# Two-layer adaLN transformer on one core: PSUM as six single banks given to any step, and products on a constant in TensorE's early gaps

## The chip, the core and the metric

One core of a Trainium2 chip runs the whole program. The metric is the device time of one execution in microseconds (us). The kernel before took 738.96 us (median of three runs, 737.72 to 743.27). The profiled execution took 738.34 us, and its trace spans 736.6 us.

Names of engines in the rows: PE is TensorE's matmul, PEld its weight load, DVE is VectorE, ACT is ScalarE, POOL is GpSimd, SP is SyncE, which issues all DMAs (SPq in the rows).

## What is computed

Four batches of 512 tokens with 128 channels go through two layers. Each layer is attention and then a mixture of experts, both behind a layer norm that is scaled and shifted per batch, and both added back with a gate:

```
for each layer:
    sa, ca, ga, sb, cb, gb = (silu(c) @ wmod) split in six; ga, gb pushed away from zero
    h = layernorm(x) * (1 + ca) + sa
    x = x + ga * attention(h)
    h = layernorm(x) * (1 + cb) + sb
    x = x + gb * experts(h)
```

Attention has 16 heads of 8 channels. In layer 0 a query sees the keys at a distance of up to 256 tokens; in layer 1 eight windows of 64 tokens overlap by half. Each row of scores goes through a softmax with its maximum taken away. The experts are eight of width 256, with the two best per token weighed by a softmax (layer 0 adds a ninth that all tokens use): `(silu(h @ w1) * (h @ w3)) * weight @ w2`, all in float32 accuracy.

## The kernel before

**Jobs and steps.** A job is one layer of one batch: eight jobs, 0 to 3 in layer 0 and 4 to 7 in layer 1. Each job is cut into named steps, and each step belongs to one engine: `norm`, `xh`, `xT`, `hT` (normalise and transpose), `qk`, `qk_copy`, `split`, `mid`, `low` (make q and k and cut them into three bfloat16 parts), `store` and `load` (through DRAM into stacks in which one matmul of 48 rows multiplies all pairs of parts), `v`, `v_copy`, `max` and `take` (scores once for their row maxima: 32 steps in a job of layer 0, 4 in one of layer 1), `split_max`, `max_T`, `mT`, `m_store`, `m_load` (the maxima become three more rows of the stack), `scores` and `exp` (the scores again, minus the maximum, and their exponential), `cut`, `pv`, `oT`, `out_T`, `att`, `att_T`, `attT`, `project`, `gated`, then `r_norm` to `cw_load` for the routing, and per unit of 128 hidden channels `g`, `tanh`, `silu`, `u`, `hid`, `weigh`, `down` (18 units in a job of layer 0, 16 in layer 1), and last `y`, `y_T`, `out`.

**Order.** `followers()` lists what each step comes after, and `schedule()` plays all steps through with the costs of the table `STEPS` and hands out an order; `SOONER` moves the urgency of a stage of a job. Each engine then runs its steps in that order, strictly one after the other, with waits on semaphores. A step that waits holds up everything behind it on its engine. `PATIENCE` and `BEGIN` are constants of that play.

**PSUM.** It has eight banks of 512 float32 per partition. Before the change they are tied to purposes: `mb` (two banks) for the maxima, the projections and the small transposes, `eb` (two) for the scores and the way out of attention, `gu` (two) for g and u, `side` (one) for the sum over keys, and `y_ps` (one) for the sum over experts. `buffer_of` says which step uses which. A step fills its buffer only when the taker of the one before has emptied it: `wait_empty` on TensorE. A pair of heads fills both banks of `mb` or `eb`, and one instruction of VectorE (`take`, L980) or ScalarE (`exp`, L862) reads both. Only in job 0 do `max` and `scores` alternate with `gu`. The steps `u` wait for the `hid` before.

**Float32 products.** A g or u is three matmuls of 512 columns (L1112 to L1114), a `down` is one float32 matmul that the chip runs as two (L1280).

Of the kernel before, what the change touches and what calls it, by code (L numbers as in the profile page):

```python
# [7 lines left out]
BF16 = mybir.dt.bfloat16  # L8
# [5 lines left out]
P = 128  # L14
# [41 lines left out]
N_EXP = [GROUPS * T, T]  # L56
N_SCORE = [2 * N_EXP[0], N_EXP[1]]

JOBS = [(l, b) for l in range(LAYERS) for b in range(B)]
LAST = len(JOBS) - 1  # L60
SPARE_FROM = LAST - 1
# [5 lines left out]
    qk=("PE", 1.75, 1.75, 0.2), qk_copy=("ACT", 1.4, 1.4, 0.2), split=("DVE", 1.5, 1.5, 0.1),  # L67
    mid=("ACT", 1.2, 1.2, 0.2), low=("DVE", 1.5, 1.5, 0.1), store=("SP", 0.4, 0.4, 3.5),
    v=("PE", 0.9, 0.9, 0.2), v_copy=("DVE", 1.2, 1.2, 0.1), bias=("POOL", 2.1, 2.1, 0.1), fold=("POOL", 0.5, 0.5, 0.1), load=("SP", 1, 1, 7),
    max=("PE", 0.6, 1, 0.2), take=("DVE", 1.15, 1.25, 0.1), split_max=("DVE", 2.1, 2.1, 0.1), max_T=("PE", 0.3, 0.3, 0.2),  # L70
    mT=("ACT", 0.6, 0.6, 0.2), m_store=("SP", 0.1, 0.1, 2.2), m_load=("SP", 0.2, 0.2, 2.5),
    scores=("PE", 0.4, 1, 0.2), exp=("ACT", 0.95, 2.1, 0.2), cut=("POOL", 0.7, 0, 0.1), pv=("PE", 0.9, 1.1, 0.2),
    oT=("ACT", 0.6, 0.6, 0.2), out_T=("PE", 0.9, 0.9, 0.2), att=("DVE", 1.2, 1.2, 0.1), att_T=("PE", 0.45, 0.45, 0.2),
# [3 lines left out]
    cw_T=("PE", 0.45, 0.45, 0.2), cwT=("ACT", 0.6, 0.6, 0.2), cw_store=("SP", 0.1, 0.1, 2.3), cw_load=("SP", 0.1, 0.1, 4),  # L77
# [3 lines left out]
    out_store=("SP", 0.1, 0.1, 2), w_load=("SP", 0.2, 0.2, 3.5),  # L81
    w_hi=("ACT", 0.6, 0.6, 0.2), w_lo=("POOL", 1.3, 1.3, 0.1))


BEGIN = 14
PATIENCE = 0.05
STAGE_OF = {name: stage for stage, names in dict(
    start="norm xh xT hT qk qk_copy split mid low store v v_copy bias fold load", max="max take split_max max_T mT m_store m_load",
# [3 lines left out]
    for name in names.split()}  # L92
SOONER = dict(start=[-8, -10, 15, -9, -126, -5, -105, -71],
              max=[-14, -19, -11, 0, -5, 1, -143, 94],
              exp=[37, 214, -9, 32, -11, -13, -31, -48],
              out=[-9, -2, -9, 160, 9, -151, -37, 86],
              route=[6, 11, 117, 231, 75, 153, 166, 137],
              ffn=[-11, -4, -22, -9, -3, -27, 2, -70],
              weights=[-277, -435, -375, -369, -258, -396, -175, -156])


def followers():
# [12 lines left out]
    for j, (l, b) in enumerate(JOBS):  # L115
# [4 lines left out]

        def end(name, count, back=1):
# [3 lines left out]
        chain(j, "xh xT hT qk qk_copy split mid low store", [("norm", 0, j), prior("xT")])  # L125
        after["hT", 0, j] += [x for x in (prior("v"),) if x]
        after["qk_copy", 0, j] += [x for x in (prior("store"),) if x]
        after["store", 0, j] += [x for x in (prior("load"),) if x]
        add(("v", 0, j), ("qk", 0, j))
        add(("v_copy", 0, j), ("v", 0, j), end("pv", N_EXP, VALUES))  # L130
        add(("bias", 0, j), ("xh", 0, j), prior("bias"))
        add(("fold", 0, j), prior("fold"), prior("project"))
        add(("load", 0, j), ("store", 0, j), end("scores", N_SCORE, STACKS))
        for n in range(N_MAX[l]):
            add(("max", n, j), ("load", 0, j) if n == 0 else ("max", n - 1, j), prior("max_T") if n == 0 else None)
            add(("take", n, j), ("max", n, j), prior("split_max") if n == 0 else ("take", n - 1, j))
# [4 lines left out]
        for n in range(N_EXP[l]):  # L141
# [4 lines left out]
            if l == 0:  # L146
                add(("cut", n, j), ("exp", per * n + per - 1, j))
# [3 lines left out]
            if l == 1 or n % T == T - 1:  # L151
                add(("oT", n, j), ("pv", n, j), prior("out_T", 1))
# [1195 lines left out]
```

## Time and profile before

| what | us |
|---|---|
| median of three runs | 738.96 |
| the profiled execution, its span | 738.34, 736.6 |
| TensorE busy | 642.3 (87%) |
| VectorE busy | 452.1 (61%) |
| ScalarE busy | 334.5 (45%) |
| GpSimd busy | 290.8 (39%) |
| first product on the stacks (first `max`, job 0) | starts at 57.01 |
| first `scores` of job 0 | starts at 103.78 |
| first product of the experts (`g`, job 0) | starts at 169.63 |
| last `y_T` | starts at 732.51 |

A table by stretches reads best when the cuts lie at those starts: before the first expert product the engines wait on chains of short steps, and behind it TensorE has work of several jobs at hand. The profile gives matmuls modelled ends, so a run of short matmuls with small gaps counts as fully busy.

### The profile page before, as it was taken

What the parts mean: (1) busy time and instruction counts of PE and PEld (TensorE: products, weight loads), DVE (VectorE), ACT (ScalarE), POOL (GpSimd) and SP (SyncE); (2) the same over time, 40 slices, a digit from 0 to 9 for tenths busy, and PEclk for the clock granted to TensorE, in tenths of its full rate; (3) what the DMA queues carried; (4) which work ended last, traced back from release to release, by engine and by line L of the source; (5) the groups of instructions that cost most, each with busy time, mean ns of one, the idle gap of its engine ahead of it and who ended that gap; (6) DMA issues with size and microseconds to landing.
All of it is one profiled execution on the core that took longest, in us unless ns stands there. A gap on an engine that the chain in (4) does not pass through costs nothing. (4 is left out here: it accounts for less than half of the span.)

```text
span 736.6 us, 12082 instructions
## 1 busy us (share of the span) xinstructions
PE 642.3 (87%) x4472; PEld 329.8 (45%) x4472; DVE 452.1 (61%) x915; ACT 334.5 (45%) x509; POOL 290.8 (39%) x323
## 2 busy tenths in 40 slices
PE   3437869849889999899999999999989899999997
PEld 2212212324223554234644456666655466665563
DVE  2319945664657876676745546685758756566553
ACT  0422048504656234654476566457443273742221
POOL 3643003111134341263444465166564434454554
PEclk9975559967999999999999999999999999999999
DMA  5587010410022700031062106243475611021210
GB/s 121 143 192 151 21 49 1 65 21 7 1 73 72 101 7 1 3 85 29 7 128 74 30 21 130 60 110 85 117 141 112 108 43 40 32 72 44 72 45 15
DMA packets 32155, 48.36 MB, mean 66 GB/s; under 512 B 5344, under 2 KB 19684, under 8 KB 30500
## 3 DMA queue, kind: packets, MB, share of 16 engines
q1 hardware_dynamic: 32096, 47.59, 28.3%
q8 instruction: 36, 0.59, 0.4%
q14 instruction: 23, 0.19, 0.1%
HBM read 39.60 MB, written 7.87 MB: 64 GB/s over the span
## 5 line engine op out<-in xcount | busy, mean ns | idle before, releaser
L773 POOL TENSOR_TENSOR hid_w<-hid,cw_all 128x512 f32<-128x512 f32 x128 | 165.3, 1292 | 161.6 <-DVE hid L1072 113.6
L980 DVE TENSOR_REDUCE M<-mb 128x2 f32<-128x768 f32 (+1 forms) x112 | 121.9, 1089 | 73.3 <-PE mb L1159 72.6
L1063 DVE SCALAR_TENSOR_TENSOR silu<-silu,gu 128x512 f32<-128x512 f32 x120 | 82.2, 685 | 104.8 <-ACT silu L888 104.3
L1112 PE MATMUL gu<-h_hi,w_hi 128*128 128x512 f32 x248 | 140.0, 565 | 7.3 <-DVE silu L1063 5.0
L1280 PE MATMUL y_ps<-hid_w,w_dn 128*128 128x512 f32 x272 | 141.4, 604 | 3.8 <-POOL hid_w L773 2.9
L862 ACT ACTIVATE probs<-eb 128x1024 f32<-128x1024 f32 (+1 forms) x112 | 102.9, 919 | 72.2 <-PE eb L1188 72.1
L888 ACT ACTIVATE silu<-gu 128x512 f32<-128x512 f32 x120 | 71.5, 596 | 112.3 <-PE gu L1114 103.7
L746 POOL TENSOR_SCALAR_AFFINE_SELECT probs<-probs 128x512 f32<-128x512 f32 x64 | 40.9, 639 | 172.1 <-ACT probs L862 172.1
L1114 PE MATMUL gu<-h_hi,w_lo 128*128 128x512 f32 x248 | 98.9, 399 | 0.0
L1113 PE MATMUL gu<-h_lo,w_hi 128*128 128x512 f32 x248 | 98.8, 398 | 0.0
L1072 DVE TENSOR_TENSOR hid<-silu,gu 128x512 f32<-128x512 f32 x120 | 82.1, 684 | 21.9 <-PE gu L1114 16.3
L1156 PE MATMUL mb<-ks,qs 48*128 48x384 bf16 (+1 forms) x224 | 46.4, 411 | 28.6 <-DVE M L980 17.7
L1112 PEld LDWEIGHTS gu<-h_hi,w_hi 128*128 128x128 f32 x248 | 47.3, 191 | 52.1 <-issue 34.1
L1204 PE MATMUL side<-probs,V 128*9 128x384 f32 (+1 forms) x512 | 62.2, 559 | 3.3 <-POOL probs L746 3.2
L1280 PEld LDWEIGHTS y_ps<-hid_w,w_dn 128*128 128x128 f32 x272 | 47.8, 190 | 24.0 <-issue 12.5
L1113 PEld LDWEIGHTS gu<-h_lo,w_hi 128*128 128x128 f32 x248 | 47.8, 193 | 14.9 <-issue 14.0
L1114 PEld LDWEIGHTS gu<-h_hi,w_lo 128*128 128x128 f32 x248 | 47.4, 191 | 11.5
L1188 PE MATMUL eb<-qs,ks 51*128 51x512 bf16 (+1 forms) x224 | 41.7, 369 | 6.1 <-ACT probs L862 4.2
L1156 PEld LDWEIGHTS mb<-ks,qs 48*128 48x128 bf16 x224 | 11.2, 96 | 69.1 <-DVE M L980 40.8
L868 ACT ACTIVATE probs<-eb 64x1024 f32<-64x1024 f32 x32 | 32.5, 1015 | 8.0 <-PE eb L1106 7.8
L1188 PEld LDWEIGHTS eb<-qs,ks 51*128 51x128 bf16 x224 | 10.8, 93 | 56.3 <-ACT probs L862 28.6
L779 POOL TENSOR_TENSOR w_lo<-w_raw,w_hi 128x512 fp32r<-128x512 f32 x17 | 22.0, 1300 | 27.9 <-ACT w_hi L902 27.8
(153 smaller groups left out, 758.0 us busy)
## 6 DMA issues: line engine op xcount, KB each, us to landing
cw_all<-cw_dram SPq DMA_DIRECT2D x64, 256.0 KB, 3.5
w_raw<-wexp SPq DMA_DIRECT2D x17, 256.0 KB, 4.0
qs<-q_dram SPq DMA_DIRECT2D x32, 128.0 KB
q_dram<-q_parts SPq DMA_DIRECT2D x16, 192.0 KB, 2.8
k_dram<-k_parts SPq DMA_DIRECT2D x16, 192.0 KB, 3.2
ks<-k_dram SPq DMA_DIRECT2D x16, 192.0 KB
w_dn<-wexp SPq DMA_DIRECT2D x17, 128.0 KB, 3.6
qs<-q_dram SPq DMA_DIRECT2D x32, 64.0 KB
```

The costliest lines, as they stand in the source:

```text
L773: pool.tensor_tensor(hid_w[:, unit(j, n) % HOLD, :], hid[:, n % 2, :], cw_all[:, i % RING, :], ALU.mult).then_inc(f_hw, 1)
L862: act.activation(prob[:, i % 2, 2 * two:2 * two + 2, lo:hi], pair_of("scores", n, j)[:, :, lo:hi], ACT.Exp, scale=SCALE).then_inc(taking(" ...
L888: act.activation(silu[:, n % 2, :], g_tile(j, n), ACT.Tanh, scale=0.5).then_inc(f_th, 1)
L980: dve.reduce_max(M[:, t, pair, :], pair_of("max", n, j)[:, :, lo:hi], AX.X).then_inc(taking("max", n, j), 1)
L1063: dve.scalar_tensor_tensor(out=silu[:, n % 2, :], in0=silu[:, n % 2, :], scalar=1.0, in1=g_tile(j, n), op0=ALU.add, op1=ALU.mult).then_inc ...
L1072: dve.tensor_tensor(hid[:, n % 2, :], silu[:, n % 2, :], u_tile(j, n), ALU.mult).then_inc(f_hid, 1)
L1112: pe.matmul(out_ps, w_hi[:, e, c0:c0 + P], h_hi[:], start=True, stop=False)
L1113: pe.matmul(out_ps, w_hi[:, e, c0:c0 + P], h_lo[:], start=False, stop=False)
L1114: return pe.matmul(out_ps, w_lo[:, e, c0:c0 + P], h_hi[:], start=False, stop=True)
L1156: pe.matmul(into[:, half, lo:hi], qs[i][r:r + TOP, pair, P * t:P * t + P], ks[i][r:r + TOP, pair, lo:hi], start=True, stop=True)
L1204: mm = pe.matmul(side[COL * h:COL * h + HD + 1, lo:hi], V[j % VALUES][:, kt, 4 * g + h, :], prob[:, n % 2, h, lo:hi], start=(i == 0), stop ...
L1280: pe.matmul(y_ps[:], w_dn[:, e, D * c:D * c + D], hid_w[:, unit(j, n) % HOLD, :], start=n == 0, stop=n == UNITS[l] - 1).then_inc(f_dn, 1)
```

## The change

**PSUM.** `mb`, `eb` and `gu` go. Six single banks, `room[0]` to `room[5]`, are given to any step that fills PSUM; `side` and `y_ps` stay. `schedule()` picks the bank that was emptied last and notes it in `bank`; the semaphores count by bank. A step in `WIDE` (`max`, `scores`) takes two banks, one for each head of its pair, and they are emptied one at a time: twice as many `take` and `exp`, each over one bank. `u` gets a bank of its own in place of its fixed one.

**Steps.** `qk`, `qk_copy`, `split`, `mid`, `low`, `store` and `load` are split into a row for q and one for k. `out_T` and `att` go by single tiles of tokens. `v` follows `hT` directly.

**Products on a constant.** In the stretch ahead of the first `g`, wherever the played time leaves TensorE a gap, `spin` steps fill it: 352 matmuls of 512 columns in all, of the bfloat16 identity with itself, into `y_ps`, which nothing else uses yet.

**Numbers of the play.** `MOVED` and `PACE` let DMAs share a rate, the first weight load follows the first k load, and `STEPS` and `SOONER` have other values (one row of the latter is shown).

```diff
+BANKS = 6
+LEAD = 2
+WIDE = {"max": 2, "scores": 2}
...
+SPIN = 0.23
...
-SOONER = dict(start=[-8, -10, 15, -9, -126, -5, -105, -71],
+SOONER = dict(start=[104, 106, 98, -314, -348, -59, -488, -143],
...
-        add(("v", 0, j), ("qk", 0, j))
+        add(("v", 0, j), ("hT", 0, j))
...
-            add(("w_load", k, j), weights("w_load", k - 1), weights("w_lo", k - 2),
+            add(("w_load", k, j), weights("w_load", k - 1) or ("k_load", 0, 0), weights("w_lo", k - 2),
...
+        if s[0] in TAKERS:
+
+            for part in fills(s):
+                k = max((k for k in banks if banks[k] <= t), key=lambda k: (banks[k], k))
+                del banks[k]
+                holds[part] = bank[part] = k
+        for name, takers in TAKERS.items():
+            if s[0] == takers[-1]:
+                banks[holds.pop((name, *s[1:]))] = t + cost[s] + 0.1
...
+    spins, at = [], BEGIN
+    for t, i, s in sorted(out):
+        if STEPS[s[0]][0] == "PE":
+            if s[0] == "g":
+                break
+            n = int((t - at) / SPIN)
+            if n > 0:
+                spins.append((at, -1, ("spin", n, 0)))
+            at = t + cost[s]
+    return sorted(out + spins), bank
...
-        mb = ps("mb", [P, 2, SEQ])
-        eb = ps("eb", [P, 2, SEQ])
+        room = [ps(f"room{k}", [P, SEQ]) for k in range(BANKS)]
         side = ps("side", [P, SEQ])
-        gu = ps("gu", [P, 2, SEQ])
-        g_ps, u_ps = gu[:, 0, :], gu[:, 1, :]
         y_ps = ps("y_ps", [P, SEQ])
...
-                        act.activation(prob[:, i % 2, 2 * two:2 * two + 2, lo:hi],
-                                       pair_of("scores", n, j)[:, :, lo:hi], ACT.Exp,
+                        act.activation(prob[:, i % 2, n % 4, lo:hi], into[:, lo:hi], ACT.Exp,
                                        scale=SCALE).then_inc(taking("scores", n, j), 1)
...
-                        dve.reduce_max(M[:, t, pair, :], pair_of("max", n, j)[:, :, lo:hi],
+                        dve.reduce_max(M[:, t, pair, half:half + 1], into[:, lo:hi], AX.X).then_inc(taking("max", n, j), 1)
...
+                if name == "spin":
+                    for _ in range(n):
+                        pe.matmul(y_ps[:], ident_b[:], ident_b[:].unsqueeze(1).to_broadcast([P, T, P]), start=True, stop=True)
...
                     for half in range(2):
                         r = ROWS * half
-                        pe.matmul(into[:, half, lo:hi], qs[i][r:r + TOP, pair, P * t:P * t + P],
+                        pe.matmul(both[half][:, lo:hi], qs[i][r:r + TOP, pair, P * t:P * t + P],
                                   ks[i][r:r + TOP, pair, lo:hi], start=True, stop=True)
```

What the change does to the order is best seen at three places. The first is SyncE's queue of DMAs from the stores of job 0 on. `w_raw` and `w_dn` are an expert's weights, `q_dram` and `k_dram` the stores of the parts, `qs` and `ks` the stacks. Before:

```order
L684 DMA w_raw<-wexp 128x512
L687 DMA w_dn<-wexp 128x256
L623 DMA q_dram<-q_parts 64x3x512 x2
L627 DMA k_dram<-k_parts 64x3x512 x2
L684 DMA w_raw<-wexp 128x512
L687 DMA w_dn<-wexp 128x256
L642 DMA qs<-q_dram 16x4096
```

And now:

```order
L654 DMA q_dram<-q_parts 64x3x512 x2
L661 DMA k_dram<-k_parts 64x3x512 x2
L674 DMA qs<-q_dram 16x4096
...
L689 DMA ks<-k_dram 8x4096
L654 DMA q_dram<-q_parts 64x3x512 x2
L661 DMA k_dram<-k_parts 64x3x512 x2
L720 DMA w_raw<-wexp 128x512
L723 DMA w_dn<-wexp 128x256
```

Ahead of the first stack load stood five weight loads (three more followed right behind the last one); now the first weight load comes behind both stack loads of job 0 and the stores of job 1.

The second place is ScalarE's stream at the start, which held the weights' rounding (`w_hi`) between the short steps of the batches. Before:

```order
L795 ACTIVATE xh_a<-X,shift_a,rstd_a 128x128 x4
L902 ACTIVATE w_hi<-w_raw 128x512
L802 ACTIVATE hT_a<-mb,modT 128x512
L902 ACTIVATE w_hi<-w_raw 128x512
L811 ACTIVATE q_parts<-mb,bq_sb 128x512
L812 ACTIVATE k_parts<-mb,bk_sb 128x512
```

And now:

```order
L830 ACTIVATE xh_a<-X,shift_a,rstd_a 128x128 x4
L838 ACTIVATE hT_a<-room,modT 128x512
L848 ACTIVATE q_parts<-room,bq_sb 128x512
L848 ACTIVATE k_parts<-room,bk_sb 128x512
L830 ACTIVATE xh_a<-X,shift_a,rstd_a 128x128 x4
L852 ACTIVATE q_parts<-qf 128x512
```

The first `w_hi` now stands behind the `hT` of all four batches. The third place is TensorE's stream in the maxima of job 0, where L1156 and L1159 are a `max` (its scores and its mask). Before:

```order
L1156 MATMUL mb<-ks,qs 128x384 x2
L1159 MATMUL mb<-cut_late,ident_b 128x128 x2
L1156 MATMUL gu<-ks,qs 128x384 x2
L1159 MATMUL gu<-cut_late,ident_b 128x128 x2
L1156 MATMUL mb<-ks,qs 128x384 x2
```

And now:

```order
L1160 MATMUL y_ps<-ident_b 128x512 x4
L1196 MATMUL room<-ks,qs 128x384 x2
L1199 MATMUL room<-cut_late,ident_b 128x128 x2
L1172 MATMUL room<-hT_a,wq_sb 128x512
L1196 MATMUL room<-ks,qs 128x384 x2
L1199 MATMUL room<-cut_late,ident_b 128x128 x2
L1160 MATMUL y_ps<-ident_b 128x512 x4
```

L1160 is the product on the constant, L1172 the q product of a later batch. Between two `max` steps there now stand four products on the constant, or a q, k or `xT` of a later batch. Counted over TensorE's stream, 98 of the 352 lie ahead of the first `max`, 161 from there to the first `scores` of job 0 (145 of them ahead of `max_T`), and 93 from there to the first `g`. The same count shows what else lies ahead of the first `g` now and lay behind it before: six `max` and two `scores` steps of later jobs, one `logits`, the q and k products of one batch and one `v`.

## Rows read from the trace of the kernel before

**Rows 1.** The page: granted clock of TensorE in 40 slices, in tenths.

```profile
PEclk9975559967999999999999999999999999999999
```

**Rows 2.** Table by stage: stretch, length, busy by engine (count), clock, DMA share, GB/s.

```profile
57.00:91.00 34.00, 28.82 (x129) 8.09 (x130) 33.44 (x34) 3.18 (x7) 5.33 (x5) 0.50 0.45 93
...
169.60:736.60 567.00, 536.57 (x3909) 291.57 (x3908) 359.34 (x749) 276.91 (x420) 245.80 (x251) 0.98 0.26 60
```

The five busy times in such a line are, in this order, PE, PEld, DVE, ACT and POOL.

**Rows 3.** Timeline, 14 to 60 us: start, length, engine, line, operation, idle before.

```profile
25.29 0.63 ACT L902 ACTIVATE w_hi<-w_raw 128x512 fp32r<-128x512 f32 x1 [3.58 <-DMA w_raw<-wexp]
...
44.58 0.30 SPq L653 DMA_DIRECT2D ks<-k_dram  x1
...
54.53 0.63 ACT L902 ACTIVATE w_hi<-w_raw 128x512 fp32r<-128x512 f32 x1 [10.59 <-DMA w_raw<-wexp]
...
57.01 0.50 PE L1156 MATMUL mb<-ks,qs 48*128 48x384 bf16 x2 [8.90 <-ACT hT_a L802]
```

**Rows 4.** Table of one stretch, columns as in Rows 2.

```profile
40.00:50.00 10.00, 4.83 (x15) 2.14 (x14) 2.29 (x6) 2.07 (x4) 4.47 (x7) 0.80 0.99 206
```

**Rows 5.** Timeline: VectorE in the maxima, ScalarE in the exponentials, of job 0.

```profile
73.43 1.21 DVE L980 TENSOR_REDUCE M<-gu 128x2 f32<-128x1024 f32 x1
74.56 1.21 DVE L980 TENSOR_REDUCE M<-mb 128x2 f32<-128x1024 f32 x1
...
84.62 0.96 DVE L980 TENSOR_REDUCE M<-gu 128x2 f32<-128x768 f32 x1
...
114.91 1.02 ACT L862 ACTIVATE probs<-gu 128x1024 f32<-128x1024 f32 x1
115.81 0.60 ACT L829 ACTIVATE oT<-side 128x512 f32<-128x512 f32 x1
```

**Rows 6.** Timeline of TensorE where it has no gap, at full clock.

```profile
325.56 0.39 PE L1156 MATMUL mb<-ks,qs 48*128 48x512 bf16 x2
...
326.10 0.39 PE L1188 MATMUL eb<-qs,ks 51*128 51x512 bf16 x2
326.42 0.50 PE L1112 MATMUL gu<-h_hi,w_hi 128*128 128x512 f32 x1
...
329.28 0.39 PE L1113 MATMUL gu<-h_lo,w_hi 128*128 128x512 f32 x1
329.51 0.39 PE L1114 MATMUL gu<-h_hi,w_lo 128*128 128x512 f32 x1
...
362.46 1.02 PE L1132 MATMUL mb<-hT_a,wq_sb 128*128 128x512 f32 x2
```

**Rows 7.** Timeline of TensorE from `max_T` to the first `scores` of job 0.

```profile
96.24 0.40 PE L1168 MATMUL mb<-ident_b,m_parts 128*48 128x128 bf16 x4 [2.30 <-DVE kf L959]
...
103.78 0.61 PE L1188 MATMUL eb<-qs,ks 51*128 51x512 bf16 x2 [1.72 <-DMA qs<-m_dram]
```

**Rows 8.** Table between changes of the granted clock, columns as in Rows 2.

```profile
45.90:93.70 47.80, 32.76 (x138) 9.50 (x136) 36.77 (x43) 5.65 (x11) 7.09 (x6) 0.50 0.47 97
...
151.70:175.60 23.90, 14.55 (x58) 6.97 (x59) 10.94 (x17) 5.02 (x9) 2.22 (x3) 0.50 0.01 4
...
206.40:209.80 3.40, 3.40 (x18) 0.72 (x16) 0.00 (x0) 2.09 (x3) 0.37 (x1) 0.50 0.03 5
```

**Rows 9.** Waits, 169.6 to 736.6 us: who for whom, us in total, times, longest.

```profile
PE gu L1112 <- DVE silu L1063: 5.0, 5, 2.9
PE mb L1156 <- DVE M L980: 4.6, 7, 1.0
PE eb L1188 <- ACT probs L862: 4.2, 5, 1.1
...
PEld eb L1188 <- ACT probs L862: 21.8, 29, 1.4
...
PEld mb L1156 <- DVE M L980: 18.1, 22, 1.3
```

**Rows 10.** The page, a costly group: busy us, mean ns, idle before.

```profile
L1204 PE MATMUL side<-probs,V 128*9 128x384 f32 (+1 forms) x512 | 62.2, 559 | 3.3 <-POOL probs L746 3.2
```

More of the change, by code:

```diff
@@ L124, in followers @@
         add(("norm", 0, j), ("out", 0, j - B) if l else None, prior("xh"))
[L125 to L128, printed above, removed]
-        add(("v", 0, j), ("qk", 0, j))
-        add(("v_copy", 0, j), ("v", 0, j), end("pv", N_EXP, VALUES))
+        chain(j, "xh xT hT", [("norm", 0, j), prior("xT")])
@@ L233, in schedule @@
     clock = dict.fromkeys(able, 0.0)
-    holder, emptied, out = {}, {}, []
+    bank, moving = {}, 0.0
+    banks, holds, out = {k: 0.0 for k in range(BANKS)}, {}, []
     def when(s):
         t = max(clock[STEPS[s[0]][0]], ready[s])
-        buffer = buffer_of(*s)
-        if buffer is None:
-            return t
-        if buffer in holder:
+        need = WIDE.get(s[0], 1) if s[0] in TAKERS else 0
+        if need > len(banks):
             return None
-        return max(t, emptied.get(buffer, 0))
+        return max(t, sorted(banks.values())[need - 1]) if need else t
     while any(able.values()):
@@ L271, in schedule, with fills @@
                 able[STEPS[x[0]][0]].append(x)
[L272 to L280 removed]
+    spins, at = [], BEGIN
[8 more added lines that the diff above has]
+    return sorted(out + spins), bank
+def fills(step):
+    name, n, j = step
+    return [(name, WIDE.get(name, 1) * n + k, j) for k in range(WIDE.get(name, 1))]
+TAKERS = {"xT": ("hT",), "q": ("q_hi", "q_rest"), "k": ("k_hi", "k_rest"), "v": ("v_copy",), "max": ("take",), "max_T": ("mT",),
           "r_xT": ("r_hT",), "logits": ("top",), "cw_T": ("cwT",),
           "scores": ("exp",), "out_T": ("att",), "att_T": ("attT",), "project": ("gated",),
[L283 to L295 removed]
+          "g": ("tanh", "silu"), "u": ("hid",), "y_T": ("out",)}
 def expert_of(l, i):
@@ L310, in upto, with unit, unit_at @@
     return l * B * per_run[0] + b * per_run[l] + n
+def unit(j, n):
+    return upto(j, UNITS, n)
+def unit_at(i):
+    for j in range(len(JOBS)):
+        if 0 <= i < unit(j, UNITS[JOBS[j][0]]) and i >= unit(j, 0):
+            return i - unit(j, 0), j
 def adaln_two_layers(nc, x, cT, wmod, wq, wk, wv, wo, bq, bk, bv, bo, router, ebias, wexp, out):
-    plan = order()
-    turn, count = {}, {}
+    timed, bank = schedule()
+    plan = [s for _, _, s in timed]
+    turn, count = {}, [0] * BANKS
     for step in plan:
-        buffer = buffer_of(*step)
-        if buffer is not None:
-            turn[step] = count.get(buffer, 0)
-            count[buffer] = turn[step] + 1
+        if step[0] in TAKERS:
+            for part in fills(step):
+                turn[part] = count[bank[part]]
+                count[bank[part]] += 1
     with ExitStack() as ctx:
```

519 lines of the change are left out of this document (253 added, 266 removed).

## The prediction

> **What bounds the kernel now.** I read the page first: TensorE is busy 87% of the span, no other engine more than 61%, and the granted clock lies at half in several slices before 180 us and at full in nearly all behind [rows 1]. So the program has two parts, and I cut the span at its own events. Up to the first expert product (169.6 us) TensorE waits or runs at half clock; from there it is busy 536.6 of 567.0 us while VectorE is busy 359 and ScalarE 277 [rows 2]. In the second part only TensorE's own time, its clock and its waits count.
>
> The first part has three bounds, one after the other. The maxima of job 0 start at 57.01, when TensorE had been idle 8.90 us, because the buffer `mb` still held the transposes of a later batch: their reader `hT` stood on ScalarE behind a `w_hi` that waited 10.59 us for an expert's weights and ran at 54.53 [rows 3]. The DMA engines were 0.99 busy meanwhile, at 206 GB/s [rows 4]. Then the maxima are VectorE's: it is busy 33.4 of 34.0 us, at half clock of TensorE, which costs nothing there [rows 2]. Then come chains of short steps, with half clock from 151.7 to 175.6 [rows 8].
>
> **The sum.** It is made against the profiled execution: span 736.6, time 738.3, so 1.7 outside the span; that is 0.6 below the median of 738.96. About 1% (7 us) is what a measurement tells from no change.
>
> *Start of the first `max`.* Three weight loads of 384 KB are no longer ahead of or among the stack loads (one ahead, two behind the last at 44.58 [rows 3]): 1.15 MB at 206 GB/s is 5.6 us. The bank wait is gone, since `hT` comes ahead of every `w_hi` and the `max` takes other banks: 57.0 less 54.5, 2.5 us. q is stored without waiting for k's product, and `hT` does not wait 3.58 us for `w_hi`; against that, the 22 products on the constant ahead of the first transposes take 22 x 0.46 = 10 us at half clock and end near 25, where `hT` ran before. I keep 3 us of this. Together 11: the first `max` at 46. Bounds: 57 (nothing gained), 42 (all of the idle time behind 44.58 gone, and the 3).
>
> *Prices on TensorE.* From starts where it has no gap [rows 6]: a `max` of 512 columns 326.10 less 325.56, 0.54 us, so 0.5 as the mean over both widths; a `scores` 0.32; a pass of 512 columns 329.51 less 329.28, 0.23 us, which is the nearest row to a product on the constant at full clock (0.46 at half). A q or k product 1.0 [rows 6]. Four products of 128 columns 0.4 [rows 7], a `pv` 62.2 / 64 = 0.97 [rows 10].
>
> *From the first `max` to the first `scores` of job 0.* TensorE: 32 `max` 16.0, 145 on the constant 33.4, four q and k 4.0, one `xT` 0.4: 53.8 to `max_T`. VectorE: a `take` over 1024 columns comes every 1.13 us and is busy 1.21, one over 768 is busy 0.96 [rows 5], so 256 columns cost 0.25. By that line a single bank takes 1.13 - 0.50 = 0.63 us at 512 columns and 0.50 at 384: 36.2 for 64 of them, and with eight steps of q and k over 512 columns 41.2. So TensorE, by its fillers, is the slower: it becomes the bound here. Behind `max_T` the chain through `mT`, DRAM and back stays at 103.78 less 96.24, 7.5 us [rows 7]; the six `max` and 16 fillers behind it fit. Together 61.3, where it was 46.8: the first `scores` at 107, 3.5 us later than before. The early start is eaten.
>
> *From there to the first `g`.* 34 `scores` 10.9, 32 `max` 16.0, 16 `pv` 15.5, 93 fillers 21.4, and `max_T`, `v`, four `out_T`, `att_T`, `project`, `r_xT`, `logits` 5.2: 69.0, against 65.8 before. I add no waits, because the fillers stand where the waits were played. `g` at 176.3, 6.7 later than before.
>
> *Behind it.* Out of the 567.0 goes what now lies ahead: six `max` 3.0, two `scores` 0.6, one `logits` 0.8, q and k of a batch 2.0, one `v` 0.8: 7.2. Half clock: TensorE comes to the first `g` at full clock, so the 6.0 us to 175.6 and three stretches of 3.4, one of which is shown [rows 8], cost half of about 16: 8 us gone. Waits for buffers: TensorE idles 5.0 + 4.6 + 4.2 = 13.8 us for `silu`, `take` and `exp` to empty `gu`, `mb` and `eb` [rows 9]. With six banks free to all, and `u` no longer behind the `hid` before, I take 12 of it. The waits of the weight loads for the same readers, 21.8 + 18.1 [rows 9], lie mostly beside running matmuls; I count none, and they are the upper bound. 567.0 - 7.2 - 8 - 12 = 539.8.
>
> 176.3 + 539.8 + 1.7 = **718 us**, 20 less than the profiled execution (2.8%).
>
> *Costed at nothing.* The extra `take` instructions behind the first `g` (64 in layer 0, 16 in layer 1) add 80 x 0.13 (2 x 0.63 - 1.13) = 10.4 us to VectorE, which is idle 208 of those 567 us; the extra `exp` add between 0 and 0.18 us each (two of 0.60 against 1.02 [rows 5]) on ScalarE, idle 290. If that cover went, it would be where `hid` or `exp` ends last before a product. The weight loads moved back: the first expert is wanted at 176, and nine loads of 384 KB take 17 us at the rate of [rows 4], after 46. A `max` that needs two banks holds what is queued behind it on TensorE, `g` and `down` among them; what is late next is then VectorE's `take`, since it reads both in turn. The end of the program (last `y_T`, `out`, store) is the same.
>
> **Rivals.**
>
> *Hidden waits go too* (0.17). The 40 us of waits of the weight loads are not all beside work: the profile models matmul ends, so short gaps count as busy. If 16 go, 702. For it: 51 such waits of up to 1.4 us [rows 9]. Against: TensorE's visible idle time is only 30 us in the stretch. The weight loads are busy 291.6 of its 567.0 us [rows 2], 51%. The Trainium skill (Trainium Kernel Development and Optimization, "Performance Expectations") calls matmul busy time a bad measure, since matmuls are pipelined, and the share of the weight loads a good one; by 51% there would be more room than by 95%, and this rival, at 702, would be the likelier. The rows do not decide it.
>
> *The banks did not bind* (0.13). A single pool moves the waits from one name to another: a pair that wants two banks waits for two. None of the 12 comes back: 730, and with a few us more of them, 733. For it: in the dense stretch [rows 6] TensorE has no gap to give. Against: the 13.8 us named above.
>
> *The fillers run at half clock, slower than before* (0.06). They are 352 passes that TensorE must get through before what is behind them. If the clock stays at half through the maxima of job 0, 145 fillers and the 32 `max` double: 33 + 16 = 49 us, 767. It decides from 20 / 0.23 = 87 fillers at half clock, where the gain is gone. For it: the clock stayed at half from 45.9 to 93.7 although TensorE was busy 32.8 of 47.8 us [rows 8]. Against: fillers leave no gap, and after 169.6, where TensorE worked without one, it rose at 175.6.
>
> *The start does not come earlier* (0.05). The stacks themselves (1.5 MB) end last, and the weights only stood beside them: +11, 729.
>
> *More falls of the clock* (0.04). TensorE moving from bank to bank has short gaps, and each fall costs half of 3.4 us [rows 8]; eight more make 14 us, 732. The Trainium skill (TensorE: Matmul & The Clock Gate, "A second HAM failure mode: psum-queue depth-cycling") describes this for a kernel that cycles through banks. The trace shows three falls behind 180 us with four buffers, so it bears this out weakly.
>
> **How the numbers follow.** My forecast has 0.55 and its own range of 706 to 730: the start 4 earlier to 5 later, 5 either way on the fillers' rate, 3 on the waits. The range of 8 in 10 reaches from 702 (the first rival) to 735 (the second and the last); left out are the fillers at half clock and the tails of the others. Below 731.6 (1% under the median) lie nearly all of the forecast, the first rival, most of the fourth and half of the second: faster 0.85. Within 1%: 0.09, from the second and the last. Slower 0.06.
>
> **What will show it.** The first `max` near 46, the first `scores` near 107, the first `g` near 176, and 540 us from there to the end. The granted clock at full from about 25 us to the end. TensorE's busy time in the first 176 us nearly the whole, VectorE no longer without a gap in the maxima of job 0. Behind the first `g`, waits of TensorE for `silu`, `take` and `exp` of under 3 us in all. The forecast fails if the maxima of job 0 take over 65 us (fillers slow), if the clock row shows half in them, or if the idle time behind `g` is still about 30 us.

## The result, and the profile after

The changed kernel took 731.3 us (median of four runs, 725.3 to 732.6) beside 738.3 us of the kernel before on the same chip: a ratio of 0.986, 95% interval 0.982 to 0.991. The profiled execution took 730.0 us with a span of 728.3. So it is faster by 1.4%, clear of the noise: 8.3 us from trace to trace, where the forecast said 20. The time lies inside the range of 8 in 10 (702 to 735) and just outside the forecast's own (706 to 730).

The granted clock, by the page, in 40 slices (answers [rows 1]):

```profile
PEclk9999999999999999999999999999999999999999
```

The table by stretches, columns as in [rows 2]: the load of the stacks of job 0, its maxima to `max_T`, its exponentials to the first `g`, and the rest.

```profile
30.00:40.00 10.00, 9.79 (x47) 4.96 (x45) 6.51 (x24) 4.71 (x10) 5.37 (x11) 1.00 0.67 141
40.00:52.00 12.00, 7.60 (x38) 3.83 (x38) 2.95 (x7) 1.97 (x5) 1.69 (x2) 0.96 0.72 114
52.40:106.60 54.20, 54.20 (x285) 20.70 (x285) 43.14 (x77) 10.56 (x17) 10.50 (x8) 0.95 0.48 117
113.30:184.70 71.40, 67.89 (x471) 24.13 (x469) 42.57 (x104) 38.98 (x80) 13.55 (x22) 0.98 0.19 36
184.70:728.30 543.60, 524.81 (x3860) 291.34 (x3860) 350.83 (x798) 282.49 (x540) 244.17 (x251) 1.00 0.26 61
```

The timeline at the events (answers [rows 3, 7]): last stack load issued, first `max`, `max_T`, first `scores`, first `g`.

```profile
40.67 0.30 SPq L689 DMA_DIRECT2D ks<-k_dram  x1
...
52.40 0.50 PE L1196 MATMUL room<-ks,qs 48*128 48x384 bf16 x2 [4.74 <-DMA ks<-k_dram]
...
106.61 0.40 PE L1205 MATMUL room<-ident_b,m_parts 128*48 128x128 bf16 x4
...
113.32 0.39 PE L1221 MATMUL room<-qs,ks 51*128 51x512 bf16 x2
...
184.71 0.50 PE L1147 MATMUL room<-h_hi,w_hi 128*128 128x512 f32 x1 [0.68 <-ACT probs L899]
```

The waits of TensorE behind the first `g` (answers [rows 9]):

```profile
PE y_ps L1300 <- POOL hid_w L808: 3.5, 5, 1.0
PE room L1196 <- DMA ks<-k_dram: 2.7, 1, 2.7
PE side L1237 <- POOL probs L781: 2.2, 3, 1.4
PE room L1147 <- ACT probs L899: 1.5, 3, 0.7
```

Three things are to be seen. In the maxima TensorE is busy 54.20 of 54.20 us and VectorE 43.14, where VectorE had been the bound before [rows 2]. The first `g` comes 15 us later than before, in spite of a start that is 4.6 earlier. And from there to the end it takes 543.6 us in place of 567.0: TensorE is idle 18.8 us and not 30.4, and the waits at `gu`, `mb` and `eb` of 13.8 us are gone but for 2.2 at an `exp` (1.5 ahead of a `g`, 0.7 ahead of a `y_T`) and 0.9 at a `take`.

| piece | before | forecast | after | forecast missed by |
|---|---|---|---|---|
| start to first `max` | 57.0 | 46 | 52.4 | +6.4 |
| to first `scores` | 46.8 | 61.3 | 60.9 | -0.4 |
| to first `g` | 65.8 | 69.0 | 71.4 | +2.4 |
| to the end of the span | 567.0 | 539.8 | 543.6 | +3.8 |
| outside the span | 1.7 | 1.7 | 1.7 | 0 |

### The profile page after: what moved, and what is told of

It reads as the page before. It is cut to its first block, busy times and chain, and to the rows that moved or that the text cites. A ratio compares the mean times of both kernels' runs of the same rounds, so it can differ in the third digit from the quotient of the medians.

```text
span 728.3 us, 13511 instructions
## 1 busy us (share of the span) xinstructions
PE 691.0 (95%) x4824; PEld 359.2 (49%) x4824; DVE 459.8 (63%) x1059; ACT 349.6 (48%) x669; POOL 289.2 (40%) x323
## 4 chain that ended last, share of the span: by engine, by line
PE 81%; DMA 6%; ACT 4%; DVE 3%; SPq 3%; issue 2%; POOL 1%; POOLq 0%; ACTq 0%; DVEq 0%
PE y_ps L1300 15%; PE room L1147 11%; PE y_ps L1160 8%; PE room L1149 8%; PE room L1148 8%; PE side L1237 7%; PE room L1221 5%; PE room L1196 5%; DMA ks<-k_dram 4%; PE room L1199 4%; PE room L1172 2%; ACT probs L905 2%; PE side L1244 2%; PE room L1251 1%; PE room L1139 1%
## 5 line engine op out<-in xcount | busy, mean ns | idle before, releaser
L1015 DVE TENSOR_REDUCE M<-room 128x1 f32<-128x384 f32 (+1 forms) x256 | 147.1, 618 | 48.3 <-PE room L1199 46.6
L899 ACT ACTIVATE probs<-room 128x512 f32<-128x512 f32 (+1 forms) x256 | 127.7, 546 | 73.5 <-PE room L1221 72.9
L1093 DVE SCALAR_TENSOR_TENSOR silu<-silu,room 128x512 f32<-128x512 f32 x136 | 93.1, 685 | 105.6 <-ACT silu L924 104.8
L1147 PE MATMUL room<-h_hi,w_hi 128*128 128x512 f32 x272 | 151.0, 555 | 2.1 <-ACT probs L899 1.5
L924 ACT ACTIVATE silu<-room 128x512 f32<-128x512 f32 x136 | 81.4, 598 | 147.9 <-PE room L1149 140.8
L1148 PE MATMUL room<-h_lo,w_hi 128*128 128x512 f32 x272 | 107.8, 396 | 0.0
L1149 PE MATMUL room<-h_hi,w_lo 128*128 128x512 f32 x272 | 107.8, 396 | 0.0
L1102 DVE TENSOR_TENSOR hid<-silu,room 128x512 f32<-128x512 f32 x128 | 87.8, 686 | 23.0 <-PE room L1149 18.0
L1160 PE MATMUL y_ps<-ident_b 128*128 128x512 bf16 x352 | 93.6, 394 | 0.0
L1147 PEld LDWEIGHTS room<-h_hi,w_hi 128*128 128x128 f32 x272 | 51.5, 189 | 48.9 <-issue 31.2
L1148 PEld LDWEIGHTS room<-h_lo,w_hi 128*128 128x128 f32 x272 | 51.9, 191 | 16.2 <-issue 14.8
L1196 PE MATMUL room<-ks,qs 48*128 48x384 bf16 (+1 forms) x256 | 47.0, 363 | 11.6 <-DMA ks<-k_dram 10.3
L1160 PEld LDWEIGHTS y_ps<-ident_b 128*128 128x128 bf16 x352 | 33.6, 102 | 31.9 <-issue 8.4
L1196 PEld LDWEIGHTS room<-ks,qs 48*128 48x128 bf16 x256 | 12.5, 93 | 64.9 <-issue 50.2
```

Source lines behind the costliest of these rows:

```text
L899: act.activation(prob[:, i % 2, n % 4, lo:hi], into[:, lo:hi], ACT.Exp, scale=SCALE).then_inc(taking("scores", n, j), 1)
L1015: dve.reduce_max(M[:, t, pair, half:half + 1], into[:, lo:hi], AX.X).then_inc(taking("max", n, j), 1)
L1093: dve.scalar_tensor_tensor(out=silu[:, n % 2, :], in0=silu[:, n % 2, :], scalar=1.0, in1=home("g", n, j)[:], op0=ALU.add, op1=ALU.mult).th ...
L1102: dve.tensor_tensor(hid[:, n % 2, :], silu[:, n % 2, :], home("u", n, j)[:], ALU.mult).then_inc(taking("u", n, j), 1)
L1147: pe.matmul(out_ps, w_hi[:, e, c0:c0 + P], h_hi[:], start=True, stop=False)
L1148: pe.matmul(out_ps, w_hi[:, e, c0:c0 + P], h_lo[:], start=False, stop=False)
```

## Experiments

All ratios are to the kernel before, run beside it, with a 95% interval. "Without fillers" means without the products on the constant; the kernel without any is the base of several edits.

### The fillers: none, and none behind the first `max`

```diff
-            n = int((t - at) / SPIN)
-            if n > 0:
+            if n > 10 ** 6:
```

> The changed kernel without its 352 products on the constant; banks, steps and order are its own. In the changed kernel the first max starts at 52.4, the first scores of job 0 at 113.3, the first g at 184.7, and 543.6 us follow; TensorE is busy 54.2 of 54.2 us from 52.4 to 106.6. My theory: the fillers are more than TensorE can take in the maxima and in the stretch behind them. Without them VectorE bounds the maxima again (it is busy 43.1 us in them), so 50 us from the first max to the first scores in place of 60.9, 67 to the first g in place of 71.4, the start 2 us earlier (the first transposes don't stand behind 22 fillers), and half clock in most of the first 175 us costs some 4 us behind the first g: 50.5 + 50 + 67 + 547.5 + 1.7 = 717. Rival: the full clock that the fillers hold is what the change gains. Then the short chains behind the maxima run as long as now, and the first g comes at 183 or later and the rest takes 550: 735 or more. The clock goes to half either way.

715.6 us, ratio 0.966 (0.962 to 0.969). Its table, from the first `max`, over `max_T`, the first `scores` and the first `g`, to the end:

```profile
50.70:96.15 45.45, 33.47 (x141) 9.99 (x141) 41.17 (x77) 10.53 (x17) 10.51 (x8) 0.58 0.57 140
96.15:102.06 5.91, 5.36 (x29) 1.75 (x30) 4.63 (x10) 2.39 (x3) 1.26 (x1) 0.50 0.06 17
102.06:169.85 67.79, 53.75 (x377) 19.59 (x376) 42.90 (x107) 38.70 (x80) 13.60 (x22) 0.83 0.21 37
169.85:714.70 544.85, 526.54 (x3860) 292.08 (x3860) 350.25 (x797) 281.94 (x540) 244.55 (x251) 0.99 0.27 61
```

The theory holds in each piece (50.7, 51.4, 67.8 and 544.9 against 50.5, 50, 67 and 547.5). The maxima run at a clock of 0.58 and are still 9 us shorter to `max_T`: the clock that the fillers hold buys 1.3 us behind `g` at most, and the fillers cost 14.9 ahead of it. (The 1.3 is no more than what traces of one order differ by: over the kernels with this order below, with fillers, the stretch behind `g` took 541.6 to 549.8 us.)

The second kernel stops the fillers at the first `max` (`if s[0] == "g"` becomes `"max"`).

> The changed kernel with products on the constant only ahead of the first max (68 of the 352; the gap just ahead of the first max and all later gaps stay empty). By my theory the start stays at 52 or a little before, and from there it is as without any: 50 us to the first scores, 67 to the first g, 547 behind: 52 + 50 + 67 + 547 + 1.7 = 718, so 1 us more than with none. By the rival (the clock held by the later fillers pays) it stays at 730 or above. If it comes out faster than the kernel without any by over 3 us, the fillers ahead of the first max pay by themselves.

719.3 us, ratio 0.970 (0.967 to 0.974). Its first `max` came at 53.2, `scores` 50.4 later, `g` 67.1 later, and 547.8 to the end: as the theory had it, and the rival falls. It is 3.7 us slower than with no filler at all, but the two intervals overlap.

### The weight loads behind the stacks, alone

```diff
-            add(("w_load", k, j), weights("w_load", k - 1), weights("w_lo", k - 2),
+            add(("w_load", k, j), weights("w_load", k - 1) or ("load", 0, 0), weights("w_lo", k - 2),
```

> The kernel before with one edge added: the first weight load comes behind the stack loads of job 0, so that no expert's weights are on the DMA engines before them. This is the first term of the forecast by itself. My theory after the trace of the change: the stack loads took 11 us for themselves there, at 114 to 141 GB/s with the weights gone, and only the wait of hT behind the expert's rounding and the queueing behind five weight loads go. The first max moves from 57.0 to 51 or 52 and the time from 738.3 to 733. Rival A: all of the forecast's 11 us, first max at 46, 727. Rival B: the stacks end last in any case and nothing moves: 738.

733.7 us, ratio 0.990 (0.987 to 0.994). The timeline at the first and the last stack load, the first `max` and the first `g`:

```profile
35.98 0.34 SPq L642 DMA_DIRECT2D qs<-q_dram  x1
...
41.15 0.30 SPq L653 DMA_DIRECT2D ks<-k_dram  x1
...
50.39 0.50 PE L1156 MATMUL mb<-ks,qs 48*128 48x384 bf16 x2 [5.20 <-DMA ks<-k_dram]
...
162.86 0.80 PE L1112 MATMUL gu<-h_hi,w_hi 128*128 128x512 f32 x1
```

The start gains 6.6 us, a little more than the 5 to 6 of my theory, and not 11: the loads still end 9.2 us behind the last issue, and the first weight load now follows 0.3 us behind it. Of the 6.8 us at the first `g` 3.8 are lost behind it (570.8 us to the end): the same 3909 matmuls keep TensorE busy for 540.0 us in place of 536.6. Whether that belongs to the edit or to this one execution is not shown.

### The fillers in the kernel before

The same rule for the fillers was put into `schedule()` of the kernel before.

> The kernel before with products on the constant by the same rule in its own gaps: 269 of them, 89 ahead of the first max, 95 from there to the first scores of job 0, 85 from there to the first g. Its buffers and its order stay. My theory: they hold the clock at full, which gives half of the 6 us and of two or three dips of 3.4 us behind the first g (some 6 us), and they are in TensorE's way ahead of the first max (2 us) and in the maxima (95 x 0.23 = 22 us into a gap that is hardly larger): the first g 4 us later, so 736, no change that can be told. Rival: the clock is the gain of the whole change: 731 or below.

734.8 us, ratio 0.992 (0.989 to 0.995). The number is near the expectation's (736), and the rival's 731 is not reached; but the reason given is wrong: the first `g` comes 2.7 us earlier and not 4 later. Behind it 565.3 us are left in place of 567.0, with TensorE busy for 536.2 of them in place of 536.6, so the fillers bring hardly anything there. Its table from the first `max` to `max_T`, the first `scores` and the first `g`:

```profile
56.48:95.68 39.20, 37.78 (x209) 12.66 (x209) 36.65 (x43) 5.70 (x11) 5.34 (x5) 0.93 0.44 81
95.68:103.43 7.75, 6.07 (x37) 2.47 (x37) 3.56 (x5) 1.87 (x2) 0.00 (x0) 1.00 0.43 114
103.43:166.92 63.49, 62.31 (x441) 22.55 (x442) 36.96 (x55) 33.42 (x45) 13.61 (x22) 1.00 0.18 26
```

The maxima take 39.2 us with fillers as without. Two stand beside each take of 1.13 us, and a `max` at full clock with two of them (0.54 + 0.46) just fits. The same rule fits in one kernel and not in the other, because the number of fillers comes from the play's gaps: in the changed kernel these hold four or five (0.9 to 1.2 us), which with a `max` of 0.54 is more than the two takes of 0.62 us beside them.

### Fewer fillers

```diff
-SPIN = 0.23
+SPIN = 0.38
```

> The changed kernel with fewer products on the constant: one for every 0.38 us of a played gap in place of every 0.23, so that two or three and not four or five stand between two max. In the kernel before with fillers two stood beside each take of 1.13 us and its maxima took 39.2 us, as without any; in the changed kernel without fillers VectorE's takes bound the maxima at 45.5 us. My theory: the fillers pay by the clock where they fit beside VectorE and cost where they don't. Then the maxima take 45 to 46 (VectorE's again), the stretch to the first g 66 and the clock is at full from there: 52 + 45.5 + 6 + 66 + 543.5 + 1.7 = 715, at best 4 below the kernel without any (715.6 us). Rival: any filler costs what it lasts, since chains of short steps wait for TensorE behind it: 720 or more.

709.8 us, ratio 0.962 (0.958 to 0.966); 181 fillers. The profiled execution took 706.9, the fastest of its six. Its table, same cuts but without `max_T`:

```profile
46.06:94.94 48.88, 45.07 (x255) 15.90 (x255) 45.50 (x88) 13.00 (x20) 11.79 (x9) 0.97 0.55 132
94.94:161.54 66.60, 57.29 (x415) 20.50 (x415) 42.47 (x104) 38.51 (x80) 13.60 (x22) 0.95 0.21 38
161.54:705.10 543.56, 525.00 (x3860) 290.72 (x3860) 350.79 (x798) 281.93 (x540) 244.54 (x251) 1.00 0.25 61
```

The clock is kept and VectorE bounds the maxima again: 48.9 us to the first `scores` in place of 60.9, 66.6 to `g` in place of 71.4, the same 543.6 behind. That is my theory but for its first term: it had the first `max` at 52 and so 715 in all, and the first `max` came at 46.1. The timeline of TensorE shows the little waits for `take` that a bound by VectorE leaves:

```profile
71.74 0.39 PE L1196 MATMUL room<-ks,qs 48*128 48x512 bf16 x2 [0.55 <-DVE M L1015]
72.06 0.28 PE L1199 MATMUL room<-cut_early,ident_b 128*128 128x128 bf16 x2
72.18 1.03 PE L1160 MATMUL y_ps<-ident_b 128*128 128x512 bf16 x4
73.53 0.39 PE L1196 MATMUL room<-ks,qs 48*128 48x512 bf16 x2 [0.33 <-DVE M L1015]
```

This version beats both kernels; against the 715.6 of no fillers its 6 us are at the edge of the noise, as the two intervals overlap. Fewer still (`SPIN = 0.5`, 144 fillers):

> One product on the constant for 0.5 us of played gap everywhere (144). Theory: as long as the clock stays at full and TensorE is not the bound of the maxima the number does not matter: 708 to 711. Rival: with one or two between two max the clock goes to half in the maxima and the chains behind them, and the time goes back towards the 715.6 without any.

711.8 us, ratio 0.962 (0.959 to 0.965), the same within the noise, with the clock at 0.93 from the first `max` to `max_T`: the number doesn't matter where it fits.

### Where the start's part belongs

The edit tells `schedule()` whether a `max` has been met: fillers at one for 0.23 us (or none) ahead of it, at one for 0.38 behind.

> The changed kernel as it is, once more, for a second trace of its start and a time beside the kernels of this group. In its first trace the last stack load was issued at 40.7 and the first max started 11.7 us later, at 52.4; in nine of the other eleven kernels the stack loads took 7.8 to 9.2 us from there. Theory A: the slow landing was chance, since the DMA traffic is the same; the first max comes at 48 to 50 now and the rest is as before, so 726 to 731. Theory B: it belongs to this kernel (its 98 products on the constant ahead of the first max, as in the kernel with 68, which took 12.1 us); 52 to 53 again, 730 to 732.

> Products on the constant at one for 0.23 us of played gap ahead of the first max (86), as in the changed kernel, and at one for 0.38 us behind it (124), as in the kernel of 709.8 us. It parts the cost of the fillers ahead of the first max from that of those in the maxima. My theory: nearly all of the 20 us between the two kernels lies behind the first max: first max within 2 us of the changed kernel run beside it, 6 + 45.5 from there to the first scores, and 710 to 712 in all. Rival: the fillers ahead of the first max hold up the chain xT, q, k of batch 0 and the start: 714 or more.

> None of the products ahead of the first max (apart from 18 in the gap just ahead of it), one for 0.38 us of played gap behind it (124). Theory: ahead of the first max DMAs set the end and neither clock nor fillers matter by more than 2 us, so 709 to 712 like its neighbours. Rival A: the clock held in the first 50 us pays there (q_store came at 29.1 with thin fillers and at 32.9 without any): 713 or more. Rival B: fillers there only cost: 707 or less.

The change again: 729.9 us, ratio 0.984 (0.980 to 0.989), first `max` at 52.18 as in the first trace:

```profile
40.12 0.30 SPq L689 DMA_DIRECT2D ks<-k_dram  x1
...
52.18 0.50 PE L1196 MATMUL room<-ks,qs 48*128 48x384 bf16 x2 [5.11 <-DMA ks<-k_dram]
```

So the late start is no chance of one execution, and theory A falls. Full then thin gave 714.2 us (ratio 0.965, 0.962 to 0.967), first `max` at 48.7, 9.2 us behind the last stack load; none then thin 711.8 us (0.959, 0.956 to 0.961), first `max` at 50.2. The intervals of these two just don't overlap (2 us by the medians, 4 by the ratios), and that of the kernel of 709.8 us overlaps both. So the fillers ahead of the first `max` cost a few us at most. The theory of 710 to 712 for full-then-thin was missed, and 714.2 is the number of its rival, though the first `max` came earlier than with none and not later. Thinning the fillers from the gap just ahead of the first `max` on makes 15.7 of the 20 us. From trace to trace (728.2 to 708.9) 3.5 of the gain lie ahead of the first `max`, where the edit takes 12 of the 98 fillers away; my theory had allowed 2. Another 11.4 lie in the stretch to the first `scores`, and 4.8 from there to `g`. But theory B isn't shown either: 12 us from the last issue were needed in the two traces of the change and in the kernel with 68 fillers, and 9.2 in the one with 86. The DMA engines are as busy in the slow landings (0.69 to 0.70, at 109 to 112 GB/s) as in the one with 86 (0.72, at 137), so the same traffic takes longer in them. Why stays open; over the traces in which the first `max` waited for these loads it was 7.8 to 12.1.

### The banks, with the order played anew

Three edits of the kernel without fillers change a rule of the banks: tied to their old purposes, a pair's two emptied together, five in place of six. The first, shortened (it also makes the first `scores` of a job wait for the last of the job before):

```diff
+def TIED(name, n, j):
+    if name in ("max", "scores"):
+        return (0, 1) if j == 0 and n % 2 else (4, 5) if name == "max" else (2, 3)
...
+    return (2, 3) if name in ("out_T", "att_T", "project") else (4, 5)
```

> The changed kernel without fillers, its six banks tied to the purposes that they had before (two for the maxima, projections and small transposes, two for the scores and the way out, one for g, one for u, the same exceptions in job 0 and the last jobs), pairs still emptied singly, and the order played anew with that. It costs nothing but the freedom to choose. The kernel without fillers takes 715.6 us, 544.9 of them behind the first g with TensorE idle 18.4; the kernel before was idle 30.4 there. My theory: the free choice is what removes those 12 us, so TensorE's idle time behind g goes back to about 30 and the time to 727. Rival: the order that goes with the new table of costs and urgencies does it, or the work moved ahead of g; then 716 to 719. Part of a loss may be that the table of urgencies was not made for tied banks.

> The changed kernel without fillers, where a pair's two banks come free together: whoever gets one of them waits until both takes (or both exp) have run, in the play and on the chip. There are as many take and exp as before the edit (one per bank). Against 715.6 us for the kernel without fillers. My theory: little of the gain is in emptying singly, since six banks hold three pairs and the second take ends 0.6 us behind the first: 716 to 718. Rival: a max or scores right behind waits 0.6 us each time in the dense stretch, 10 to 20 times, and the time is 722 to 728.

> The changed kernel without fillers, with five single banks in place of six, the order played anew. Against 715.6 us. My theory: the free choice makes six more than are needed most of the time, and five cost a few waits of max and scores, which want two at once: 718 to 722. Rival A: no difference, 716. Rival B: the banks are the bound wherever g, u and a pair are in flight, and the 12 us of waits come back: 727 or more.

They took 798.8 us (ratio 1.080, 1.075 to 1.086), 775.1 (1.047, 1.043 to 1.052) and 789.9 (1.065, 1.059 to 1.071). Every expectation was missed by 47 us and more, but for a rival that said no more than "727 or more". Their first `g` comes at 167.0, 202.6 and 168.6 us, with 631.0, 571.7 and 619.6 us behind it, of which TensorE is idle 55.6, 47.3 and 59.6; its waits at a bank add up to no more than some 25 us of that in any of them. What they have in common is a play that ran otherwise under a table of urgencies made for the six banks. So the next edit changes nothing but one number of that play:

```diff
-    max=("PE", 0.45, 1, 0.2), take=("DVE", 0.65, 0.7, 0.1), split_max=("DVE", 2.1, 2.1, 0.1), max_T=("PE", 0.3, 0.3, 0.2),
+    max=("PE", 0.45, 1, 0.2), take=("DVE", 0.66, 0.7, 0.1), split_max=("DVE", 2.1, 2.1, 0.1), max_T=("PE", 0.3, 0.3, 0.2),
```

> The changed kernel without fillers (715.6 us), with one number of the play's table of costs changed by 0.01: a take of layer 0 is played at 0.66 us in place of 0.65. Banks, steps and edges are the same; only the order that the play hands out differs. Theory: the table of urgencies fits exactly one course of the play, and any change that shifts it costs tens of us whatever it is: 740 to 760, and then the losses of the three kernels with other rules for the banks say nothing of banks. Rival: the order is robust, 714 to 720, and those losses (60 to 83 us) were the banks' own.

750.5 us, ratio 1.015 (1.010 to 1.019). A hundredth of a microsecond in the table makes 35 us, and the kernel is slower than the one before. From the first `g` to the end, table and waits:

```profile
172.50:753.40 580.90, 545.89 (x3860) 297.94 (x3860) 345.63 (x797) 281.38 (x540) 244.10 (x251) 0.94 0.24 57
```

```profile
PE room L1221 <- ACT probs L899: 10.2, 13, 1.2
PE side L1237 <- POOL probs L781: 7.5, 10, 2.7
PE y_ps L1300 <- POOL hid_w L808: 3.8, 6, 1.0
```

With the same banks and the same 3860 matmuls, TensorE is idle 35.0 us in place of 18.3, and busy 19.4 us longer, at a mean clock of 0.94 in place of 0.99. Then two of the rules got a table sought anew for them (only `SOONER` differs):

> Five banks as before (789.9 us), with nothing changed but the table of urgencies (SOONER), which was sought again for five banks. Theory: what the kernel with five banks lost was the order that fell apart under a table made for six, and the sixth bank by itself is worth little: 718 to 724, within 8 us of the 715.6 of six banks. Rival: six banks are needed, and a new table wins back only part of it: 750 or more.

> A pair's two banks come free together (775.1 us), with the table of urgencies sought again for that rule. Against 715.6 us for pairs emptied singly. Theory: most of the 60 us was the order; what is left is a few banks that stand empty for 0.6 us until the second half is taken: 720 to 735. Rival: emptying singly is itself what removes the 12 us of waits, and more, since the steps that need one bank come in between two takes: 740 or more.

Five banks: 728.3 us (ratio 0.982, 0.977 to 0.987), 62 less than under the old table and 13 more than with six. Pairs together: 730.5 us (0.989, 0.985 to 0.994), 45 less and 15 more. Behind the first `g`, table and waits (first five banks, then pairs together):

```profile
177.20:726.40 549.20, 522.57 (x3804) 296.05 (x3804) 348.95 (x810) 272.53 (x520) 240.06 (x246) 0.98 0.25 61
PE y_ps L1300 <- POOL hid_w L808: 7.1, 4, 2.7
PE room L1139 <- DMA ks<-k_dram: 5.3, 2, 4.2
```

```profile
170.40:731.90 561.50, 530.25 (x3862) 297.07 (x3860) 347.06 (x799) 281.76 (x541) 243.77 (x251) 0.98 0.25 59
PE y_ps L1305 <- POOL hid_w L813: 14.9, 12, 2.3
PE room L1226 <- DVE M L1020: 2.7, 7, 0.6
```

TensorE is idle 26.6 and 31.2 us, against 18.3 with six banks emptied singly. But little of the difference is waited for at a bank: the waits for `take` and `exp` add up to 1.8 and 5.4 us, against 3.1, while those of `down` for `hid_w` from GpSimd (it fills `y_ps`, none of the banks) are 7.1 and 14.9 in place of 3.5. So the 13 and 15 us are what the runs gave, and not the price of a bank: a better table may exist for either rule. And no table was sought anew for the tied banks, nor for the kernel before, which is the rival that these runs leave untested. The second expectation held, the first was missed by 4 us, and both rivals fell.

Last, the choice among empty banks, in the kernel of 709.8 us, with the order unchanged:

```diff
-                k = max((k for k in banks if banks[k] <= t), key=lambda k: (banks[k], k))
+                k = min((k for k in banks if banks[k] <= t), key=lambda k: (banks[k], -k))
```

> The kernel with fewer products on the constant (709.8 us), where a step gets the bank that was emptied longest ago in place of the one emptied last. The order of the steps is the same, since the play counts only how many banks are empty. My theory: the bank emptied last leaves no slack where the chip is slower than the play, and TensorE waited 2.4 us for takes and exp at a bank behind the first g and 6 us in the maxima and exponentials of job 0; with the longest empty bank these mostly go, and the time is 706 to 708, of which this measurement can tell little. Rival: those waits are for two banks when only two are there (the number, not the choice), and nothing changes: 709 to 711.

712.0 us, ratio 0.961 (0.957 to 0.965), the same as without the edit (0.958 to 0.966). The theory had put only 2 to 4 us on it, about what this measurement can tell. The trace sides with the rival: TensorE's waits for `take` and `exp` from the first `max` on add up to some 7 us, against 9 without the edit. The choice isn't what TensorE waits for.

## Why the prediction missed its size

**Start of the first `max` (the step that failed).** The sum took 11 us off it and put it at 46; it came at 52.4, and at 52.2 in a second trace, 4.6 and 4.8 us earlier than before. The first stack load, before and after:

```profile
39.51 0.48 SPq L642 DMA_DIRECT2D qs<-q_dram  x1
```

```profile
35.73 0.34 SPq L674 DMA_DIRECT2D qs<-q_dram  x1
```

It is issued 3.8 us earlier, where the sum had 3 for the chain ahead of the stacks; the kernel with only the weights behind the stacks has 3.5 of that. From there to the first `max` it takes 16.7 us where it was 17.5. So the two terms for this stretch, 5.6 for the weights and 2.5 for the bank wait, brought 0.8 together in the change, and 3.1 in that other kernel (50.39 less 35.98 is 14.4). "Three weight loads ... 1.15 MB at 206 GB/s is 5.6 us" took the rate of [rows 4], when loads of weights and stacks ran side by side, for the rate that the stacks would have alone. With the weights gone there is less to move, but it moves more slowly: 114 GB/s from 40 to 52 us, at a busy share of 0.72. And the terms were added up, though what ends last there is now the DMA (TensorE's idle time ahead of the first `max` ends with `ks`), so a bank wait that is gone is worth only what the DMA leaves of it. How the 0.8 divides between the two terms the traces do not show. The rival that the stacks end last had a chance of 0.05 and described half of the matter. None of the signs by which the forecast was to fail came; the start was not among them.

**The maxima of job 0.** 61.3 forecast, 60.9 measured, and for the reason named: TensorE is the bound by its 145 fillers.

**From the first `scores` to the first `g`.** 2.4 us more than 69.0. "I add no waits, because the fillers stand where the waits were played" left out TensorE's remaining idle time of 3.5 us; its busy time, 67.9, was 1.1 less than the sum.

**Behind `g`.** The waits came out as foretold: 12 forecast, 11.6 measured in TensorE's idle time. Its busy time fell by 11.8 us and not by 15.2: moved work 7.2 and clock 8 were too large together. By the stretches at half clock (16.2 us before, 3.4 after, the last 2 us of the span left out) 6.4 of it would be the clock and 5.4 the moved work, an estimate. Little of the clock's part is the fillers' doing: without any, the same matmuls are busy for 526.5 us in place of 524.8. The clock fell once behind `g` in either trace of the change, not three times as before, so "more falls of the clock" is refuted for it. Yet in the trace with none-then-thin fillers, the slowest of its five runs at 717.6 us, it was at half from 253.0 to 256.4, 263.2 to 266.6, 270.1 to 273.5 and 369.0 to 379.3, 20.5 us in all, and 549.8 us went from `g` to the end. The trace with the bank emptied longest ago has four falls too. So the gain by the clock is not safe in every execution. What the Trainium skill describes for a kernel that cycles through banks (TensorE: Matmul & The Clock Gate, "A second HAM failure mode: psum-queue depth-cycling") is not borne out by the change, which cycles through six banks and shows one fall where four buffers showed three; nor do the runs refute it, as the two traces with four falls cycle through the same six.

**That the 12 us belong to the banks** was an argument from names of waits. The runs support it only in part. The kernel with the same banks and a table off by 0.01 is idle 35.0 us there, and with five banks or with pairs emptied together what is lost shows mostly in waits at other places than a bank. Banks and a table that fits them gain together; neither was shown alone, and the cause of the 12 us stays open between them.

**The fillers.** The prediction had their cost right (the early start is eaten) but not what follows from it: without them the kernel gains 15 us more, and with about half of them 20.

The two rivals of larger weight: "hidden waits go too" (702) isn't borne out, as the busy time of the stretch behind `g` fell by less than forecast. The Trainium skill (Trainium Kernel Development and Optimization, "Performance Expectations"), by which matmul busy time is a bad measure, made this rival the likelier; the trace after sides with the busy time, whose idle remainder gave the right 12 us. "The banks did not bind" (730 to 733) gives the right total for the wrong reason: its 12 us did come back, and others were missing.

## What to carry to other kernels

Work that only keeps a clock up must be counted against the engine that bounds the stretch as measured, not as planned: the same rule cost nothing in one kernel and 15 us in the other, and about half the number kept the clock there at no cost that shows. What a full clock then bought was small: 4 to 6 us against no fillers at all, hardly more than the measurement can tell. When a rule of a list scheduler (here `schedule()`, which plays the steps through and hands out their order) is judged by playing it anew, its table must first be sought again; and one entry moved by a trifle shows how large the noise of the order is (here 35 us, against 8 for the whole change). The rate at which a transfer and its neighbours went together is not the rate of the transfer alone; and a wait that is taken away is worth only what the next one behind it leaves.

## What the runs showed of the hardware

The stack loads (16 and 8 partitions, rows of 8 KB) did not take the DMA engines to the rate of mixed traffic in the five traces looked at for it: 109 to 152 GB/s from the last issue to the first `max`, at a busy share near 0.7, against 206 GB/s at 0.99 in [rows 4]. From the same queue and the same loads the last landing came between 7.8 and 12.1 us behind the last issue.

Where VectorE is the bound, little is lost by TensorE's clock: at a mean granted clock of 0.58 the maxima of job 0 took 45.5 us to `max_T`, at 0.96 with thin fillers 43.3. In the kernel before they took 39.2 both without fillers and with them at 0.93.
